# A six-block decoder kernel: SiLU in one ScalarE function, tap sums on VectorE, arenas whose halves change over, and a new walk

## The edit

- SiLU is one ScalarE function, `Silu`, for the layer 0 gates (`f_hid`), expert 0 (`g_h`) and q, k, v; weights are no longer halved.
- q, k and v are one matmul each. ScalarE copies the result, scaled by the last tap, to SBUF; VectorE adds the three earlier taps with three shifted multiply-adds that read PSUM, and then ScalarE makes the SiLU. GpSimd's taps are gone.
- The shifted copies of v go by way of DRAM: one store and 4 loads for 16 copies from SBUF to SBUF.
- Additions of a tile by a matmul with the identity (`a_out`, `c_pv`, `g_b4`) are transposes that open the accumulation.
- Groups 4 to 7 use their arena with the two halves of its slots changed over, so that a group can begin in the half which its predecessor has left. Groups 6 and 7 run blocks `a_` to `c_` ahead of 4 and 5, in arenas 2 and 3, are stored in DRAM (`c_park`) and loaded again (`f_load`) before the experts.
- The walk is a new one.

```diff
+EARLY = (6, 7)
+FIRST_LAYER = (0, 1, 2, 3) + EARLY + (4, 5)
...
     def slot(g, i, n=1):
-        first = (g % NA * NSLOT + i) * GT
+        first = (g % NA * NSLOT + (i + NSLOT // 2 * (g // NA)) % NSLOT) * GT
...
+    def whole_arena(own, g):
+        if g >= NA:
+            own.wait_ge(sem(f"out{g % NA}"), 16)
+        elif g + NA in EARLY:
+            own.wait_ge(sem(f"parked{g % NA}"), 16)
...
# sync: parking, loading again, shifted copies
+        def c_park(g, k):
+            o.wait_ge(sem("normed"), n_norm["c_nb", 0, g])
+            e.dma_start(state(g), slot(g, 0)).then_inc(sem(f"parked{g % NA}"), 16)
+        def f_load(g, k):
+            o.wait_ge(sem(f"parked{a}"), 16)
+            branch_read(o, g - NA)
+            e.dma_start(slot(g, 0), state(g)).then_inc(sem(f"back{a}"), 16)
         def b_sh(g, k):
+            e.dma_start(kept, slot(g, 5)).then_inc(sem(f"v_out{a}"), 16)
+            o.wait_ge(sem(f"v_out{a}"), 16 * (g // NA + 1))
             for s in range(4):
-                for c in range(4):
-                    e.dma_start(vsh[32 * s:32 * s + 32, c, :, s:], v[32 * c:32 * c + 32, :, 0:P - s]).then_inc(
-                        sem(f"shifted{a}"), 16)
+                e.dma_start(vsh[32 * s:32 * s + 32, :, s:],
+                            kept.rearrange("(c p) m -> p c m", c=4)[:, :, 0:GT - s]).then_inc(sem(f"shifted{a}"), 16)
...
# tensor
+        def opened(f, src, b, start):
+            e.matmul(f.ap[:, part(b)], src[:, part(b)], ident, start=start, stop=False, is_transpose=True)
         def a_out(g, k):
-                e.matmul(f.ap[:, part(b)], slot(g, 3)[:, part(b)], wt("l0a", "w2T"), start=True, stop=False)
-                m = e.matmul(f.ap[:, part(b)], slot(g, 2)[:, part(b)], ident, start=False, stop=True)
+                opened(f, slot(g, 2), b, True)
+                m = e.matmul(f.ap[:, part(b)], slot(g, 3)[:, part(b)], wt("l0a", "w2T"), start=False, stop=True)
-        def conv(f, g, i):
-            for s in range(4):
-                m = e.matmul(b4(f.ap)[:, :, s:], wconv[:, i, s, :], b4(slot(g, 1))[:, :, 0:P - s], start=s == 0, stop=s == 3)
         def b_k(g, k):
-            conv(begin("b_k", g), g, 0)
+            e.matmul(f.ap, wqkv[:, part(1)], slot(g, 1), start=True, stop=True).then_inc(f.filled, 1)
...
# vector
         def gated(step, dst, g, k):
-            o.wait_ge(sem(tanh), n_tanh[step, k, g])
-            e.scalar_tensor_tensor(out=dst, in0=t, scalar=1.0, in1=f.ap, op0=ALU.add, op1=ALU.mult).then_inc(f.emptied, 1)
             e.tensor_tensor(dst, dst, f2.ap, ALU.mult).then_inc(f2.emptied, 1)
+        def earlier_taps(step, g, i, y):
+            for s in range(1, 4):
+                m = e.scalar_tensor_tensor(out=y[:, :, s:], in0=b4(f.ap)[:, :, 0:P - s], scalar=taps[:, i, s:s + 1],
+                                           in1=y[:, :, s:], op0=ALU.mult, op1=ALU.add)
...
# scalar
         def f_hid(g, k):
-            e.activation(slot(g, (8, 10, 11)[k % 3]), f.ap, ACT.Tanh).then_inc(sem("f_tanh"), 1)
+            e.activation(slot(g, 2 + k), f.ap, ACT.Silu).then_inc(f.emptied, 1)
+        def last_tap(step, g, i, y):
+            e.activation(slot(g, y), f.ap, ACT.Copy, scale=taps[:, i, 0:1]).then_inc(sem(step + "_begun"), 1)
+        def b_ks(g, k):
+            e.activation(slot(g, 7), slot(g, 7), ACT.Silu).then_inc(sem("k_made"), 1)
...
# gpsimd
-        def b_q(g, k):
-            for s in range(1, 4):
-                e.tensor_scalar(t, raw, qtaps[:, s:s + 1], None, ALU.mult).then_inc(*mark("q_tap", 3 * g + s))
-                e.tensor_tensor(b4(y)[:, :, s:], b4(y)[:, :, s:], b4(t)[:, :, 0:P - s], ALU.add).then_inc(
-                    *mark("q_conv", 3 * g + s))
```

More of the change, by code:

```diff
@@ L42 @@
[L42 to L46, removed]
@@ new lines @@
+x_sc/6 c_sc/3 f_gw/0 x_tr/7 f_hid.5/0 f_e.0-4/0 x_ex/6 c_fa/1 c_pv/2 x_q/7 f_e.5/0 c_ex/3 f_d.0-2/0 x_pT/6 x_sc/7
+x_pv/6 c_nb/1 f_d.3-4/0 c_na/2 x_ex/7 f_d.5/0 c_pT/3 x_v/7 f_tr/1 x_na/6 f_out/0 f_na/0 c_pv/3 c_hF/2 c_na/3 x_pT/7
+f_lg/1 f_mu/1 x_hF/6 c_w1/2 b_tr/0 c_hF/3 c_q/6 b_q/0 b_v/0 b_qs/0 b_q2/0 f_cnt/1 c_sc/6 f_hid.0/1 b_qn/0 b_vs/0
+b_sh/0 b_k/0 b_vT/0 c_ft/2 b_ks/0 b_k2/0 f_hid.1-2/1 b_ez/0 x_pv/7 b_ss/0 c_ex/6 c_fa/2 f_hid.3-5/1 x_na/7 f_gl/1
+c_w1/3 c_pT/6 b_fir.0-1/0 x_hF/7 c_nb/2 c_pv/6 c_q/7 f_gw/1 f_tr/2 c_sc/7 f_e.0-2/1 c_na/6 c_ft/3 c_ex/7 f_e.3-4/1
@@ new lines @@
+f_d.0/1 c_hF/6 f_e.5/1 f_d.1/1 c_w1/6 f_d.2/1 b_gg/0 f_d.3-4/1 c_ft/6 c_fa/3 c_fa/6 c_nb/3 c_nb/6 c_pT/7 c_park/6
+f_d.5/1 f_out/1 f_na/1 b_fir.2-3/0 c_pv/7 c_na/7 b_tr/1 f_lg/2 f_mu/2 f_hid.0/2 b_v/1 b_q/1 b_kk/0 b_ag/0 b_sol/0
+b_vs/1 b_sh/1 b_k/1 c_hF/7 b_qs/1 f_cnt/2 f_gl/2 b_q2/1 b_ks/1 b_k2/1 b_x.0-2/0 c_w1/7 f_hid.1/2 f_tr/3 b_x.3/0
+f_hid.2/2 b_qn/1 b_x.4/0 f_gw/2 c_ft/7 b_x.5-9/0 f_hid.3-4/2 b_ez/1 f_e.0/2 b_x.10-11/0 c_fa/7 c_nb/7 f_e.1-2/2
+c_park/7 b_vT/1 b_x.12-17/0 f_hid.5/2 b_fir.0/1 f_lg/3 b_ss/1 b_fir.1/1 f_d.0-2/2 f_e.3/2 f_mu/3 f_e.4/2 b_fir.2/1
@@ new lines @@
+f_hid.0-1/3 f_cnt/3 b_x.18/0 f_d.3/2 f_e.5/2 f_d.4-5/2 f_gl/3 f_out/2 f_hid.2-3/3 b_x.19/0 f_gw/3 f_hid.4/3
+b_x.20-21/0 f_na/2 b_x.22-23/0 f_hid.5/3 f_e.0-1/3 b_tr/2 f_e.2-3/3 b_v/2 b_vs/2 b_sh/2 b_k/2 b_ks/2 b_k2/2 f_d.0-1/3
+b_ez/2 b_fir.3/1 b_x.24-25/0 b_gg/1 f_d.2/3 f_e.4/3 b_x.26-27/0 b_kk/1 f_e.5/3 f_d.3-5/3 b_x.28-30/0 b_xo/0 f_out/3
+b_ss/2 b_vT/2 b_fir.0/2 b_q/2 f_na/3 b_qs/2 b_fir.1-2/2 b_tr/3 b_q2/2 b_gg/2 b_ag/1 b_sol/1 b_u.0/0 b_q/3 b_v/3 b_qn/2
+b_qs/3 b_k/3 b_ks/3 b_k2/3 b_p.0/0 b_vs/3 b_sh/3 b_ez/3 b_fir.3/2 b_q2/3 b_x.0/1 b_u.1/0 b_x.1/1 b_vT/3 b_kk/2
@@ new lines @@
+b_x.2-7/1 b_p.1/0 b_ss/3 b_ag/2 b_sol/2 b_x.8-9/1 b_qn/3 b_x.10-30/1 b_xo/1 b_gg/3 b_x.0/2 b_u.2/0 b_x.1-15/2
+b_fir.0-3/3 b_kk/3 b_ag/3 b_p.2/0 b_u.0/1 b_x.16/2 b_at/0 b_p.0/1 b_sol/3 b_x.17-19/2 b_u.3/0 b_us/0 b_u.1/1
+b_x.20-28/2 b_p.1/1 b_x.0-1/3 b_o/0 b_x.2-3/3 b_x.29-30/2 b_xo/2 b_x.4-11/3 b_oT/0 b_u.2/1 b_x.12-17/3 b_p.2/1 b_at/1
+b_oF/0 b_u.0/2 b_r.0/0 b_x.18-20/3 b_p.0/2 b_u.3/1 b_us/1 b_r.1/0 b_x.21-24/3 b_o/1 b_x.25-30/3 b_xo/3 b_lg/0 b_u.1/2
+b_p.1/2 b_w/0 b_oT/1 b_mx.0-2/0 b_u.2/2 b_u.0/3 b_oF/1 b_mx.3/0 b_ac/0 b_ms/0 b_p.2/2 b_at/2 b_on/0 b_r.0/1 b_p.0/3
@@ new lines @@
+b_u.3/2 b_us/2 b_r.1/1 b_u.1/3 b_nF/0 y_v/0 b_p.1/3 b_wo/0 b_o/2 b_u.2/3 y_k/0 b_na/0 b_p.2/3 b_at/3 y_tr/0 b_u.3/3
+b_us/3 b_oT/2 y_q/0 b_lg/1 y_sc/0 b_w/1 b_mx.0-2/1 y_ex/0 b_oF/2 b_o/3 y_pT/0 b_mx.3/1 b_ac/1 b_r.0/2 b_ms/1 y_pv/0
+y_na/0 b_r.1/2 b_oT/3 y_k/1 b_oF/3 b_on/1 b_nF/1 b_lg/2 b_wo/1 g_tr/0 b_w/2 b_mx.0/2 b_na/1 b_mx.1-3/2 b_ac/2 g_b0/0
+b_r.0-1/3 b_ms/2 y_tr/1 g_h.0-1/0 y_q/1 g_d.0/0 b_on/2 g_h.2/0 y_v/1 g_b1/0 y_sc/1 b_lg/3 g_b2/0 y_ex/1 g_lg/0 g_d.1/0
+b_nF/2 g_wd/0 b_w/3 y_pT/1 g_b3.0/0 g_h.3/0 y_pv/1 g_h.4/0 b_mx.0/3 g_h.5/0 b_wo/2 g_wT/0 g_d.2/0 y_na/1 g_b3.1/0
@@ new lines @@
+b_na/2 y_v/2 g_h.6/0 b_mx.1-2/3 g_b4/0 g_d.3/0 g_b5/0 b_mx.3/3 g_tr/1 b_ac/3 b_ms/3 g_h.7/0 y_tr/2 y_k/2 g_d.4-5/0
+g_b6/0 g_h.0-1/1 g_b0/1 b_on/3 g_h.8/0 g_b1/1 g_eb/0 g_e0/0 g_e1/0 g_d.0/1 y_q/2 g_b7/0 g_e2/0 g_lg/1 b_nF/3 a_load/4
+g_h.9/0 y_sc/2 y_ex/2 b_wo/3 y_k/3 g_h.2-3/1 y_pT/2 a_y/4 g_d.6-7/0 y_pv/2 g_d.8-9/0 b_na/3 g_d.1/1 a_s0/4 g_e3/0
+g_st/0 g_wd/1 y_tr/3 y_v/3 a_ga/4 g_h.4-5/1 g_b2/1 g_d.2-3/1 g_h.6/1 y_q/3 y_na/2 a_km/4 g_d.4/1 g_b3.0/1 y_sc/3
+g_tr/2 a_err/4 g_b0/2 a_dots/4 g_lg/2 y_ex/3 g_h.7/1 g_b3.1/1 g_d.5/1 y_pT/3 g_b4/1 a_c/4 g_h.0/2 g_wT/1 g_h.1/2
@@ new lines @@
+g_b5/1 a_s1/4 g_h.8-9/1 g_d.6-7/1 g_b1/2 y_pv/3 g_wd/2 g_b6/1 g_d.8/1 c_v/4 y_na/3 a_out/4 g_eb/1 g_e1/1 g_d.9/1
+g_e3/1 g_h.2/2 g_tr/3 g_e0/1 g_b2/2 g_b7/1 g_e2/1 g_h.0-1/3 g_b0/3 g_wT/2 a_na/4 a_load/5 a_y/5 x_tr/4 g_lg/3 g_b3.0/2
+x_q/4 g_st/1 c_v/5 g_b1/3 x_sc/4 g_wd/3 x_v/4 x_ex/4 g_d.0/2 g_eb/2 g_h.3/2 g_b3.1/2 x_pT/4 a_s0/5 g_d.1-2/2 x_pv/4
+x_na/4 g_b4/2 a_ga/5 g_h.2-3/3 x_hF/4 g_h.4-6/2 a_km/5 c_q/4 g_na/0 g_wT/3 a_err/5 c_sc/4 c_ex/4 g_d.3/2 g_e0/2
+g_h.7/2 g_d.4-5/2 g_h.8/2 g_e1/2 g_b2/3 g_d.0/3 g_out/0 g_b5/2 a_dots/5 g_h.4/3 c_pT/4 g_d.1-2/3 g_b3.0/3 g_eb/3 a_c/5
@@ new lines @@
+g_h.5-6/3 g_b3.1/3 a_s1/5 g_na/1 g_d.3-4/3 c_pv/4 c_na/4 a_out/5 g_e0/3 g_d.5/3 g_e1/3 g_h.7/3 a_na/5 g_d.6/2 g_b4/3
+g_d.6/3 x_tr/5 g_b6/2 g_b5/3 g_h.9/2 x_q/5 c_hF/4 g_h.8/3 x_v/5 x_sc/5 c_w1/4 g_d.7-9/2 g_e3/2 g_h.9/3 x_ex/5 g_b6/3
+g_b7/2 g_e2/2 g_d.7-8/3 x_pT/5 g_d.9/3 g_e3/3 x_pv/5 x_na/5 c_ft/4 g_st/2 c_fa/4 f_load/6 g_out/1 x_hF/5 c_q/5 g_na/2
+c_sc/5 c_ex/5 g_b7/3 g_e2/3 g_st/3 c_nb/4 c_pT/5 f_tr/4 c_pv/5 f_hid.0/4 c_na/5 f_load/7 f_hid.1-2/4 c_hF/5 g_out/2
+f_lg/4 c_w1/5 g_na/3 f_hid.3-4/4 c_ft/5 f_mu/4 c_fa/5 c_nb/5 f_cnt/4 f_gl/4 f_hid.5/4 f_tr/5 f_tr/6 f_tr/7 f_lg/5
@@ L113 @@
+g_d.7-9/7 g_e3/7 g_st/7 g_na/6 g_na/7 g_out/6 g_out/7
 """
@@ L288, in program @@
     n_var, n_norm = rank(STATS), rank(NORMED)
-    n_tanh = {**rank(("f_hid",)), **rank(("g_h",), 4)}
+    nth = {g_: i_ + 1 for i_, g_ in enumerate(FIRST_LAYER)}
     tiles = {}
-    spare = {"once_l0": slot(1, 8, 3), "once_rows": slot(2, 8, 2), "once_l1": slot(2, 10, 4)}
+    spare = {"once_l0": slot(1, 8, 3), "once_rows": slot(0, 8, 2), "once_l1": slot(0, 10, 4)}
```

(150 more changed lines are left out.)

345 lines of the change are left out of this document (148 added, 197 removed), and 1 row of the table BANKS.

## What the kernel has to compute

```python
# layer 0, experts: gate and up projections
h = silu(x @ gate.T) * (x @ up.T)
# layer 1, attention: projection, causal convolution with 4 taps per channel, silu
q, k, v = (silu(causal_dw_conv(x @ W, w_conv)) for W, w_conv in ((Wq, wq4), (Wk, wk4), (Wv, wv4)))
# layer 1, expert 0
e0 = silu(x @ sw_w1) * (x @ sw_w3) @ sw_w2
```

## Baseline

| | |
|---|---|
| device time, median of 3 | 1198.48 us (1196.82 to 1211.77) |
| the profiled execution's own time | 1203.81 us |
| its span | 1202.0 us |
| TensorE busy | 1103.1 us (92%) |
| TensorE weight load busy | 760.6 us (63%) |
| VectorE busy | 895.9 us (75%) |
| ScalarE busy | 560.2 us (47%) |
| GpSimd busy | 278.6 us (23%) |
| mean granted TensorE clock | 0.925 |
| chain that ended last | PE 57%, DVE 28%, ACT 5%, issue 3% |

### One profiled run, no edit

The page is one execution under the profiler, slowest core; times in us unless marked ns, Lnnn a source line. Parts: engine busy times, 40 slices in busy tenths (PEclk is TensorE's granted clock), DMA queues, the critical chain, the costliest instruction groups (busy, mean ns, idle before and its releaser), DMA issues.

```text
span 1202.0 us, 22464 instructions
## 1 busy us (share of the span) xinstructions
PE 1103.1 (92%) x8212; PEld 760.6 (63%) x8212; DVE 895.9 (75%) x3410; ACT 560.2 (47%) x1283; POOL 278.6 (23%) x303
## 2 busy tenths in 40 slices
PE   5888898899799999999999878999979999999997
PEld 3776555464456766777878645463635686677765
DVE  3879899853778767967868799994488866787673
ACT  2267443343222246566557763453424223566753
POOL 1222114334310112311212221335331002322101
PEclk9799799999877899999999888999988679999999
DMA  9000000012322100001111000011223210000000
GB/s 341 9 1 1 1 1 14 22 29 55 82 56 46 27 11 10 10 1 36 36 37 36 1 1 1 1 36 44 54 60 65 45 20 10 18 10 1 1 19 18
DMA packets 80670, 38.06 MB, mean 32 GB/s; under 512 B 65840, under 2 KB 74416, under 8 KB 80304
## 3 DMA queue, kind: packets, MB, share of 16 engines
q1 hardware_dynamic: 80560, 36.63, 12.0%
HBM read 22.03 MB, written 6.29 MB: 24 GB/s over the span
## 4 chain that ended last, share of the span: by engine, by line
PE 57%; DVE 28%; ACT 5%; issue 3%; DMA 2%; POOL 2%; SPq 1%; DVEq 0%; ACTq 0%; POOLq 0%
PE psum L831 5%; PE psum L935 5%; PE psum L443 5%; DVE pool L1482 4%; DVE sol_t L1479 4%; PE psum L761 3%; PE psum L927 3%; PE psum L448 3%; PE psum L698 2%; PE psum L800 2%; DVE small L1012 2%; PE psum L787 2%; PE psum L921 2%; PE psum L923 2%; ACT pool L1727 2%
## 5 line engine op out<-in xcount | busy, mean ns | idle before, releaser
L2039 POOL TENSOR_TENSOR small<-small,minus_half 128x4 f32<-128x4 f32 x88 | 90.8, 1032 | 482.1 <-DVE small L1020 481.9
L1713 ACT ACTIVATE pool<-psum 128x512 f32<-128x512 f32 x160 | 93.5, 597 | 160.5 <-PE psum L761 61.0
L1727 ACT ACTIVATE pool<-pool,small 128x128 f32<-128x128 f32 x256 | 105.2, 484 | 95.3 <-POOL small L2041 95.1
L443 PE MATMUL psum<-sb_const,pool 128*128 128x128 f32 x672 | 108.2, 299 | 15.7 <-ACT pool L1727 6.6
L443 PEld LDWEIGHTS psum<-sb_const,pool 128*128 128x128 f32 x672 | 85.7, 154 | 50.0 <-issue 23.9
L761 PE MATMUL psum<-pool,firw 128*32 128x512 f32 (+7 forms) x960 | 104.4, 591 | 6.2 <-issue 4.4
L831 PE MATMUL psum<-pool,sb_l1a 128*128 128x512 f32 x192 | 88.2, 613 | 0.0
L935 PEld LDWEIGHTS psum<-sb_l1f,pool 128*128 128x128 f32 x640 | 77.8, 192 | 13.6 <-issue 13.1
L935 PE MATMUL psum<-sb_l1f,pool 128*128 128x128 f32 x640 | 80.7, 276 | 0.0
L761 PEld LDWEIGHTS psum<-pool,firw 128*32 128x32 f32 x960 | 33.1, 114 | 68.6 <-issue 68.3
L1482 DVE TENSOR_TENSOR pool<-pool,sol_t 128x126 f32<-128x126 f32 (+22 forms) x248 | 67.0, 270 | 8.5
(11 more groups left out here) (403 smaller groups left out, 2397.5 us busy)
## 6 DMA issues: line engine op xcount, KB each, us to landing
pool<-in_cF SPq DMA_DIRECT2D x16, 256.0 KB, 3.2
pool<-scratch_kk SPq DMA_DIRECT2D x16, 256.0 KB, 4.0
pool<-in_xF SPq DMA_DIRECT2D x8, 256.0 KB, 3.4
pool<-in_x SPq DMA_DIRECT2D x8, 256.0 KB, 4.3
pool<-pool SPq DMA_DIRECT2D x32, 64.0 KB, 2.0
scratch_kk<-pool SPq DMA_DIRECT2D x32, 64.0 KB, 1.9
scratch_xt<-pool SPq DMA_DIRECT2D x16, 128.0 KB, 2.6
pool<-scratch_xt SPq DMA_DIRECT2D x32, 64.0 KB, 2.2
```

What stands on the lines that cost most here:

```text
L443: m = e.transpose(f.ap[:, part(b)], src[:, part(b)], ident)
L1713: e.activation(slot(g, i), f.ap, ACT.Copy).then_inc(f.emptied, 1)
L1727: m = e.activation(dst[:, part(b)], src[:, part(b)], ACT.Identity, bias=v["nm"][:, b:b + 1], scale=v["r"][:, b:b + 1])
L2039: e.tensor_tensor(r, r, half[:, 0:GB], ALU.pow).then_inc(*mark("inverse_std", n_var[step, 0, g]))
```

## A guess before measuring

The prediction took TensorE, busy 1103.12 of 1202.00 us, to bound the kernel. From 1198 us it took 63 for TensorE's work and 10 for idle time, and added 5 for table loads: 1130 us, range 1098 to 1165 us.

## Timing with the edit

The edit saved 5.0% of the run time.

The kernel takes 1144.24 us (median of 4, 1140.29 to 1147.0) against 1203.49 us for the kernel before in the same measurement: a ratio of 0.9502, 95% interval 0.9423 to 0.9581. It is faster, by about 5%.

What follows compares the result with a forecast made beforehand.

Steps and rivals of the forecast that it cites:

- TensorE bounds the kernel, so its work leaves the end almost one for one: Whole kernel: TensorE is busy 1103.12 of 1202.00 us; work taken off it shortens the end, if 98.88 us idle does not grow.
- TensorE's term: Key and value convolutions and identity additions on TensorE: its busy time falls by about 63 us.
- The convolution part: Key and value convolutions: three of four tap matmuls go, taking 43.8 us of a 58.4 us row of 128 instructions.
- The identity part: Three identity-matmul rows, together 34.6 us, become 96 transposes at 0.161 us, 15.5 us; so 19.1 us go.
- The new walk regains 10 us of idle time: First layer of groups 6 and 7, rich in VectorE work, moves under other stages; estimated 10 us of idle time regained.
- The table loads cost about 5 us: ScalarE: if SiLU shares no table with exp, loads of 1283 ns each are charged about 5 us.
- the prediction's way to a slower kernel: Some 60 extra table loads, 77 us, and longer VectorE tap waits hold up TensorE: about 1212 us; no chance of its own.
- VectorE loses 22 us net: VectorE: 80 gate products, 54.6 us, go; 72 tap sums replace 24 products, adding 33 us; net 22 us less.
- The rest: The forecast's two terms outside TensorE's work: 10 us of idle time regained by the walk, 5 us charged for SiLU table loads.

## Afterwards

### Why the prediction was right in direction and size, and where its terms were off

The main cause of the 5% gain is that TensorE, which is busy 92% of the span, has less to do: the key and value convolutions are one matmul in place of four, and additions by an identity matmul became transposes. With the key and value matmuls of the changed kernel issued four times over, which puts back as many instructions as the change took away, the time rose from 1145.87 to 1181.37 us; with the identity matmuls put back as well it was 1191.58 us, and the kernel before took 1199.16 us beside it. So 45.7 of about 53 us are TensorE's work.

- **TensorE bounds the kernel, so its work leaves the end almost one for one.** It held. Its idle time was 98.9 us before, 95.0 us after, 95.3 us with the four-fold matmuls and 92.0 us with all the work back: work on TensorE moves the end, and the gaps stay. "Almost" is 35.5 us of time for 41.2 us in the rows of the four-fold matmuls; TensorE's whole busy time grew by 36.6 us there.
- **The size of TensorE's term, about 63 us, was too large.** The convolution part was priced well: 43.8 us expected, 58.4 - 17.3 = 41.1 us in the rows. The identity part was the mis-sized one: 19.1 us expected, 34.6 - 23.0 = 11.6 us in the rows, about 10 us in the time. It took the price of a transpose, 0.161 us, from a row of 672 of them; the opening transposes cost 23.0/96 = 0.240 us each. One such instruction lasts 273 ns in the median in both rows. A busy time over its count depends on what stands around an instruction: transposes in a row overlap each other, and an opening transpose in two of the three steps stands alone between matmuls of other rows and gets more of its 273 ns to itself. In the time the whole term was 45.7 us.
- **The new walk regains 10 us of idle time.** This step, an estimate without a row behind it, was too large. The idle time fell by 3.9 us, and by 6.9 us (98.9 to 92.0) with TensorE's work put back; that is one profile each, and two profiles of the changed kernel differ by 2.2 us (95.0 and 97.2). More of what the walk does is that it keeps the idle time from growing. The new operations have longer chains from projection to FIR matmul and to the triangular solve (copy, three dependent tap sums, SiLU, a trip through DRAM). Under the walk of before, without early groups and with the new steps placed with some care, the same operations took 1216.66 us, 1.4% more than the kernel before, with 138.2 us of idle time. So in the two placements tried the gain on TensorE was lost without the new walk and the early groups. In that comparison the walk, the early groups and the parking in DRAM cannot be told apart, and another placement might lose less; the 70.8 us between this kernel and the changed one are what this list lost and no bound on what the walk is worth.
- **The table loads cost about 5 us.** No cost could be measured. The loads grew from 34 to 84, or 64 us of ScalarE. That is close to the 60 extra loads of the prediction's way to a slower kernel, in which loads and tap sums hold up TensorE until its gain is gone. But with Tanh in place of SiLU, and 50 loads fewer, the time was 1144.11 us against 1145.87, within the noise. The count of that rival was about right and its claim, that the loads hold up TensorE, was wrong. The Trainium skill, "ScalarE: Activation LUTs", section "What ACT_TABLE_LOAD costs", gives 1283 ns for the load, and the rows have the same 1283. The same section of the Trainium skill adds a drain of about 1380 ns for each switch, which would be an estimate of 69 us more for 50 loads. No gap of that kind stands beside most of the loads in this trace (below), and the measurement decides.
- **VectorE loses 22 us net.** It lost 41.4 us. The gate products (54.6 us) and three products of q, k and v (16.7 us) went and the tap sums (52.7 us, 741 ns each where 682 were reckoned) came: 18.6 us net. Another 7.6 us is the triangular solve, which was faster without GpSimd's tap work beside it (below); the rest is spread over many small groups and was not traced. The forecast gave this term no time of its own. The whole of what is not TensorE's work, VectorE's loss in it, is worth 7.6 us.

The forecast change was -63 - 10 + 5 = -68 us from 1198 us; it measured -59.3 us at first and -53.4 us beside the experiments, which are used here. TensorE's term was 17.3 us too large (63 for 45.7): 2.7 us of it lie in the convolutions, 7.5 us in the identity additions, and about 7 us are busy time that went (41.1 + 11.6 = 52.7 us) without showing in the end. The rest was forecast as -5 us net and measured as -7.6. Together that is about the 14.6 us between -68 and -53.4. That the rest came near its forecast is in part luck: neither of its two terms had a row behind its size, one was too large and the other could not be found.

### What to carry to other kernels

Where one engine is busy nine tenths of the span and its idle time is spread thin, count its instructions: here ScalarE took on 64 us of table loads at no cost that could be measured, while 96 matmul instructions on TensorE were worth 35 us. Price an instruction from a row in the same surroundings, as busy time over count differs by half between rows of the same instruction. An operation that moves work off the busiest engine into a longer chain may need the order of the work made anew with it; in the old order, placed in two ways, the same saving became a loss. And look at what a new step stands behind: with the zeroing of v's edges behind a step of GpSimd that waited up to 35.9 us for VectorE, TensorE waited 61.2 us for it, and 1.3 us where it stood ahead of that step and some others had moved too.
